# Another order of the preparation in a fused two-layer graph kernel: W1 loaded first, biases last, gamma and beta products behind the first ulo

## What was changed

Three things are put in another order. W1 is loaded one slot earlier, ahead of adj and x of graph 1. The biases and W are loaded one slot later, ahead of adj of graph 4. VectorE's gamma and beta products move from ahead of `Hb` of graph 2 to behind the first `ulo`, which puts them behind `W1lo` too; the centring of G follows them directly. Nothing is added or left out.

```diff
-            def load_w1_w2():
+            def load_w1():
                 sp.dma_start(W1n, W1.rearrange("(t p) d -> p t d", p=P)).then_inc(s_w1, 16)
+
+            def load_w2():
                 sp.dma_start(W2n, W2.rearrange("(t p) d -> p t d", p=P)).then_inc(s_w2, 16)
                 sp.dma_start(gamma_b, row(gamma, DH)).then_inc(s_w2, 16)
                 sp.dma_start(beta_b, row(beta, DH)).then_inc(s_w2, 16)
...
             def slot(t, k):
-                once(t, -2, load_w1_w2)
-                once(t, -1, load_rest)
+                once(t, -3, load_w1)
+                once(t, -2, load_w2)
+                once(t, 0, load_rest)
...
-                once(t, -1, gamma_beta_products)
                 if live(t, 3):
                     ...                              # Hb
...
                 if live(t, 1):
                     ...                              # ulo
+                once(t, -1, gamma_beta_products)
```

## What the kernel has to compute

```python
def hypergraph_conv(x, adj, W, b):
    H = (adj != 0).astype(x.dtype)
    w = adj.reshape(N, -1)[:, :C]                       # the first row of adj
    xw = jnp.einsum('ncd,hd->nch', x, W)
    Dn = 1.0 / jnp.einsum('nce,ne->nc', H, w)           # 0 where the sum isn't positive
    Be = 1.0 / H.sum(axis=1)
    m = Be[:, :, None] * jnp.einsum('nce,nch->neh', H, xw)
    return Dn[:, :, None] * jnp.einsum('nce,neh->nch', H, m) + b

h = relu(hypergraph_conv(x, adj, W1, b1))               # W1 is 512 x 256
h = layer_norm(h, gamma, beta)
x = layernorm(x + hypergraph_conv(h, adj, W2, b2) + x)  # W2 is 256 x 512
norm = gcn_norm(adj)                                    # D^-1/2 max(A, I) D^-1/2
x = layernorm(x + tanh(norm @ (x @ W) + b))
```

## Where the time went without the edit

| | |
|---|---|
| time, median of 3 runs | 458.72 us (455.09, 458.72, 459.60) |
| span of the profiled execution | 457.3 us |
| TensorE busy, of the span | 93% |
| VectorE, GpSimd, ScalarE busy | 91%, 83%, 72% |
| chain that ended last: TensorE, VectorE, DMA | 90%, 4%, 2% |
| issue to landing: beta; W | 6.9 us; 8.2 us |
| issue of b1, b2, b, W on SyncE | 9.88 to 11.92 us |
| first z, the first to read a bias | starts at 21.58 us |

### One profiled run, no edit

One profiled execution on the slowest core, in us unless ns is written; L12 is line 12 of the kernel. 1 busy time (PEld: TensorE's weight loads), 2 busy tenths in 40 slices (PEclk: granted clock), 3 DMA queues, 4 the chain that ended last, 5 costly groups with the idle time before them and its releaser, 6 DMA issues.

```text
span 457.3 us, 9843 instructions
## 1 busy us (share of the span) xinstructions
PE 425.9 (93%) x3220; PEld 404.8 (89%) x3220; DVE 415.6 (91%) x1072; ACT 327.1 (72%) x709; POOL 380.6 (83%) x719
## 2 busy tenths in 40 slices
PE   2689999999999999999999999999999999999742
PEld 2678999999999999999999999999999999999741
DVE  1878999999999999999999999999999999999741
ACT  3456667777787777777787778777787778776542
POOL 4547789999989899999989899999989999986533
PEclk9899999999999999999999999999999999999965
DMA  7711111222221122222221122222221121000002
GB/s 219 206 44 32 29 40 47 70 70 70 72 69 38 33 69 69 69 69 69 69 51 41 47 69 69 69 69 69 69 48 36 57 70 47 26 23 25 23 24 69
DMA packets 45465, 28.04 MB, mean 61 GB/s; under 512 B 19072, under 2 KB 44800, under 8 KB 45440
## 3 DMA queue, kind: packets, MB, share of 16 engines
q1 hardware_dynamic: 45440, 27.73, 21.8%
HBM read 19.33 MB, written 8.39 MB: 61 GB/s over the span
## 4 chain that ended last, share of the span: by engine, by line
PE 90%; DVE 4%; DMA 2%; SPq 1%; POOL 1%; ACT 1%; issue 1%; ACTq 0%; POOLq 0%
PE ps L637 82%; PE ps L729 3%; PE ps L736 3%; DMA x<-in_L_gnn_beta_dram 2%; PE ps L721 1%; DVE y L497 1%; DVE bn_y L512 0%; DVE vlo L526 0%; DVE xdlo L594 0%; PE ps L662 0%; POOL rs_o L335 0%; DVE th L453 0%; POOL res L328 0%; DVE out_t L453 0%; DVE Hb L548 0%
## 5 line engine op out<-in xcount | busy, mean ns | idle before, releaser
L320 POOL TENSOR_TENSOR hwlo<-hw,hwhi 128x512 fp32r<-128x512 f32 x32 | 45.3, 1417 | 10.9 <-ACT hwhi L374 10.9
L328 POOL TENSOR_TENSOR res<-x,th 128x512 f32<-128x512 f32 x32 | 41.5, 1298 | 8.4 <-ACT th L382 8.4
L440 ACT ACTIVATE x<-y,nb_y,rs_y 128x256 f32<-128x256 f32 x64 | 35.0, 594 | 18.0 <-POOL nb_y L298 17.9
L594 DVE SCALAR_TENSOR_TENSOR xdlo<-x,sc,xdhi 128x256 fp32r<-128x256 f32 x64 | 44.0, 728 | 2.0 <-ACT xdhi L369 2.0
L324 POOL TENSOR_TENSOR xlo<-x_t,xhi 128x512 fp32r<-128x512 f32 x32 | 44.1, 1379 | 0.0
L386 ACT ACTIVATE v<-z 128x512 f32<-128x512 f32 x32 | 20.3, 633 | 31.0 <-DVE z L602 31.0
L637 PE MATMUL ps<-Ghi,vhi 128*128 128x256 f32 x256 | 40.7, 281 | 1.4 <-DVE vlo L526 1.3
L637 PE MATMUL ps<-W1hi,uhi 128*128 128x512 f32 x128 | 40.2, 395 | 0.9 <-DVE ulo L566 0.9
L637 PE MATMUL ps<-Ghi,vlo 128*128 128x256 f32 x256 | 40.8, 282 | 0.0
L637 PE MATMUL ps<-Glo,vhi 128*128 128x256 f32 x256 | 40.8, 282 | 0.0
L637 PE MATMUL ps<-W1lo,uhi 128*128 128x512 f32 x128 | 40.3, 397 | 0.0
(11 more groups left out here) (120 smaller groups left out, 1577.6 us busy)
## 6 DMA issues: line engine op xcount, KB each, us to landing
adj_t<-in_adj_dram SPq DMA_DIRECT2D x32, 256.0 KB, 3.6
x_t<-in_x_dram SPq DMA_DIRECT2D x32, 256.0 KB, 3.0
out_dram<-out_t SPq DMA_DIRECT2D x32, 256.0 KB, 3.0
wd_t<-in_adj_dram SPq DMA_DIRECT2D x64, 1.0 KB, 2.0
z<-in_L_gnn_W_dram SPq DMA_DIRECT2D x2, 512.0 KB, 5.7
b_b<-in_L_gnn_b_dram SPq DMA_DIRECT2D x2, 256.0 KB, 5.3
x<-in_L_gnn_gamma_dram SPq DMA_DIRECT2D x1, 256.0 KB, 5.9
x<-in_L_gnn_beta_dram SPq DMA_DIRECT2D x1, 256.0 KB, 6.9
```

The source lines that it names most:

```text
L320: nc.gpsimd.tensor_tensor(hwlo[:, j2], hw[:, j2], hwhi[:, j2].bitcast(F32), ALU.subtract).then_inc(g_w, 1)
L328: nc.gpsimd.tensor_tensor(res[:, j2], x1[:, j], th[:, j2], ALU.add).then_inc(g_res, 1)
L440: last = nc.scalar.activation(x1[:, j, c], y[:, j2, c], ACT.Identity, bias=nb_y[:, j2, c:c + 1], scale=rs_y[:, j2, c:c + 1])
L594: last = nc.vector.scalar_tensor_tensor(xdlo[:, j2, c], x1[:, j, c], sc[:, j, 2 + c:3 + c], xdhi[:, j2, c].bitcast(F32), ALU.mult, ALU.sub ...
```

## A guess before measuring

TensorE, over 90% busy after the first 30 us, was taken as the bound: only its earlier leaving of the preparation counts. G transposes at about 20.7 instead of 21.47 us gain about 0.7 us, giving 458.0 us, range 455.0 to 460.3.

## Timing with the edit

About level: a run takes 0.33% more time than it did.

The changed kernel takes 458.90 us in the median of 20 runs (458.17 to 460.31); the kernel before, run 20 times beside it, 457.50 us (455.09 to 459.60). The ratio is 1.0033, with a 95% interval of 1.0019 to 1.0047: a small loss where a small gain was forecast. The executions of the kernel before spread over 4.5 us, those of the changed one over 2.1 us, and what is gone is the lower end: nothing under 458.17.

A forecast was written before the change was run, and what follows sets the result against it.

The forecast's parts named there:

- The sign: Whole kernel: a gain of about 0.7 us to 458.0 us; chances 0.05 faster by over 1%, 0.91 within, 0.04 slower.
- most of the gain would be lost before it reached the end: Preparation: the W1 product starts some 2.3 us earlier, but the G transposes need the centred products; about 0.7 us remains.
- the early ulo: VectorE, first W1 product: ulo ends near 16.4 instead of 18.73 us, so that product starts some 2.3 us earlier.
- the end of centring: VectorE, ahead of the G transposes: 16.4 + 2.54 + 1.68 = 20.6 us, against 20.41 before.
- a late adj: Load of adj of graph 2: if it lands late, the gain is perhaps nothing.
- The products: VectorE's four gamma and beta products: 2.54 us, now between the end of ulo and the centring.
- mean and centring: VectorE, from the end of ulo to the end of centring without the products: 1.68 us, as before.
- The G transposes: TensorE, behind the W1 product: it waits from near 19.0 us and starts them at about 20.7 instead of 21.47.
- the steps behind the wait: TensorE from the G transposes on: their 0.7 us earlier start was counted as the gain at the end.
- one trace of before: TensorE's first W1 product before: from 18.86 us for 2.61 us, the G transposes behind it at 21.47 us.
- the biases: Loads, now last: still in time, the burst drained by about 21 us, the first bias read at 21.58.
- the strongest way to slower: Load of W: issued near 15.7 us, it lands at 23.9, holding the first z back by 2.3 us, for 461.0 us.

The follow-up runs named there:

- run 20: Not a label, part of "run 20 times": the kernel before, unchanged, executed 20 times beside the changed kernel; median 457.50 us.

## Review

### Why the prediction was wrong

**The sign was wrong.** The forecast was 458.0 us, 0.7 us less than the 458.72 us of before; measured were 458.90 against 457.50 us, 1.4 us more, a ratio of 1.0033 (1.0019 to 1.0047). That most of the gain would be lost before it reached the end was right.

**Right: the early ulo buys an early R1 and little more.** The first W1 product was to start 2.3 us earlier and started 1.83 us earlier (17.03 instead of 18.86 us). TensorE then was to wait for the centred products and did, for 2.42 us. VectorE takes its steps in program order, and the G transposes need its centring; whether the products come ahead of ulo or behind it, their 2.5 us stand ahead of the centring.

**Mis-sized: the end of centring.** It was put at 20.6 us and came at 21.03, later than the 20.41 of before. ulo, put at 16.4 us, ended at 16.81: VectorE now begins with the thresholding of graph 2, for whose adj it waited until 14.11 us, where it began with products at 13.27. The forecast had named a late adj as the case without a gain. The products took 3.07 instead of 2.54 us (the first of them 1.30 instead of 0.69 us while GpSimd's `xlo` ran), and mean and centring 1.15 instead of 1.68; these two cancel. The G transposes started 0.39 us earlier than before, not 0.7.

**Failed: the steps behind the wait were priced as if the wait were free.** This is the main cause of the loss. The sum left the G transposes, the bias product and R0 at full speed after a wait of 2 us that the change had opened. In two traces with the moved products, one of the changed kernel and one with the products moved alone, the granted clock was at half after that wait (0.50 from 22 to 24 us), and these three steps took 4.54 and 4.56 us, against 2.95 at full clock; all three are on the chain. With ten unread products put into the wait, the changed order took 456.92 us, ratio 0.9987 (0.9965 to 1.0008), an interval that doesn't meet that of the change; it does meet that of the changed kernel's 12 later runs (1.0022, 0.9998 to 1.0046). Runs of 458 us or more fell from 49 of 68 with the moved products to 4 of 12. The old order filled in the same way took 456.57 us, with the same ratio: the loss was gone. With the biases put back but the products left moved, it stayed (1.0028, 1.0004 to 1.0052). The Trainium skill, in "TensorE: Matmul & The Clock Gate", section "HAM oscillation — how this bites in real kernels", describes a matrix kernel in which TensorE waits for a load in every step of its loop and the next step starts at the throttled clock; its waits, some 3 to 5 us, are longer than the one here. The traces show the same behind a wait of 2.88 us; and in three traces waits of 2.42 to 2.54 us passed without it, so it isn't in every execution.

**Failed: one trace of before was taken as the kernel before.** Its R1 took 2.61 us, and that was read as what R1 takes; R0, the same six matmuls, took 1.41 us a little later in the same trace, here in its chain of waits:

```profile
22.97 0.45 PE ps L666 x4
23.41 1.41 PE ps L637 x6
```

The clock was at half under R1. At the 1.63 us that R1 took in the changed kernel it would have ended near 20.5 us, with the centring done at 20.41; so at full clock the old order would have started the G transposes near 20.5 us, an estimate, ahead of the 20.7 us of the forecast and the 21.08 us of the changed kernel. The forecast gain of 0.7 us was the half clock of one execution. The baseline of 458.72 us was the median of three runs; of 119 runs of the kernel before, taken over the whole study, 25 are under 456.1 us and 43 at 458 us or more. Of 68 runs with the moved products and no filling, not one is under 456.1 us and 49 are at 458 us or more. So the order of before has the half-clock stretch too, but fewer executions that end late.

**Not all of the loss is shown to be the clock.** For most runs the mean granted clock over the span is known. It is 0.984 to 0.986 in the four traced executions with full clock both between R1 and R0 and from 430 to 435 us, and 0.972 to 0.973 in the two traced ones of the kernel before. At 0.984 or more, 12 runs of the kernel before take 454.99 to 456.42 us, 455.67 in the mean, and 11 runs with the moved products 456.17 to 456.83, 456.52 in the mean. So where the clock fell least the moved order is still 0.85 us slower, which would fit its later centring. None of these 12 runs was traced, so what makes them faster is not shown.

**Half right: the biases.** They were to land in time, since the burst had drained by 21 us; the strongest way to slower in the forecast was that W would land at 23.9 us and hold the first z by 2.3 us. In the first trace the burst drained at 23 us, W landed at 22.83 us, held z by 1.1 us and was on the chain. But it was a draw: W landed at 20.6 and 21.04 us in others with the same loads, and a z that waits for b1 alone left the time at 458.93 us. The changed loads alone took 457.69 us, ratio 1.0019 (0.9997 to 1.0042), which excludes neither no cost nor most of the loss; with unread products put into TensorE's longest gap they took 457.25 us against 456.57 for the old order so treated, ratios 0.9991 and 0.9987. So the late loads aren't the main cause, but a cost of some tenths of a microsecond stays possible.

**Open.** Why none of the first 20 runs of the changed kernel came under 458.17 us, where five of 12 did later. The one traced execution of that set had full clock in the preparation; it lost by W, which landed late, and by a half-clock stretch near the end (a granted clock of 0.73 from 430 to 435 us, 0.72 in the trace of before). That stretch made four of the eleven traced spans 1.0 to 1.7 us longer than the others from the first product with G on; how often it comes in either order isn't known. And what makes the half-clock stretch cost less in the old order, whose idle time in the preparation isn't less but lies elsewhere (2.65 and 0.87 us, ahead of R1), wasn't tried.

### What to carry to other kernels

Giving a step its input earlier buys little when the step behind it waits for the same engine's other work: follow the chain to the next step that both orders share before counting a gain. A wait that a change opens on TensorE isn't free even where it is hidden: price the steps behind it at half clock as well, and see whether the chain goes through them. Where the runs of a kernel spread by more than the effect, one trace on each side compares two draws; ask first at which clock each step of the chain ran.

### What the runs showed of the hardware

- A wait of 2.88 us on TensorE, between stretches in which it was busy, was followed by a granted clock of one half (1.2 GHz) in two executions; waits of 2.42 to 2.54 us at the same place were followed by full clock in three others. Ahead of the half clock in the kernel before with eight extra products, TensorE had idled only 0.78 and 0.85 us. Near the end, after the last product with G, all eleven traces have a wait of 1.75 or 1.76 us, and in four of them the clock was at half about 1 us after it.
- The rate of the loads fell while the biases, spread from one row to all partitions, were the oldest loads in flight: 38 to 150 GB/s for six slices of 0.8 us in the first trace of the changed kernel, where the four slices ahead of it show 266 to 338 GB/s. From 16 to 18 us the six traces with the late loads show 59 to 90 GB/s and the five others 219 to 306. Whether the spreading is the reason wasn't tried.
- A VectorE product of 128x512 took 1.75 us instead of 0.69 while GpSimd's `xlo` ran beside it, and `xlo` took 1.73 us instead of 1.27 (with the biases put back); the product ended 0.55 us behind `xlo`. In the kernel before, the thresholding `Hb` took 1.26 us instead of 0.43 beside another GpSimd step. Which step is the long one differs from order to order, and in these traces it is on the way to the centring.
